# Graph attention and three graph convolutions: two-part fp16 factors held in row halves in place of three-part bf16 factors over 96 rows

**Profile.** The page is one execution under the profiler, slowest core; times in us unless marked ns, Lnnn a source line. Parts: engine busy times, 40 slices in busy tenths (PEclk is TensorE's granted clock), DMA queues, the critical chain, the costliest instruction groups (busy, mean ns, idle before and its releaser), DMA issues.

```text
span 856.4 us, 12708 instructions; the slowest of 8 cores (850.1 to 857.1 us)
## 1 busy us (share of the span) xinstructions
PE 782.2 (91%) x4341; PEld 356.9 (42%) x4341; DVE 675.6 (79%) x1640; ACT 500.0 (58%) x896; POOL 238.4 (28%) x230
## 2 busy tenths in 40 slices
PE   6468869999999999999999999999999998999994
PEld 3244434444444444444444444444434333555542
DVE  3279999999999999999999999999968885202024
ACT  2245647777767777677776777767678877100100
POOL 3002433334333343323433244333333320000000
PEclk9997989999999999999999999999999999999997
DMA  9999643444434344643444444442123200000001
GB/s 146 197 155 197 172 134 95 119 117 118 118 106 112 112 118 128 143 115 101 119 116 118 116 111 118 112 118 84 48 71 81 84 25 1 1 2 1 2 13 24
DMA packets 36282, 82.71 MB, mean 97 GB/s; under 512 B 13802, under 2 KB 17706, under 8 KB 36218
## 3 DMA queue, kind: packets, MB, share of 16 engines
q1 hardware_dynamic: 36218, 81.91, 38.8%
HBM read 78.82 MB, written 3.07 MB: 96 GB/s over the span
## 4 chain that ended last, share of the span: by engine, by line
PE 62%; DVE 25%; ACT 5%; DMA 4%; issue 3%; SPq 1%; DVEq 0%; ACTq 0%
PE pO L626 13%; PE pB L724 11%; PE pB L598 10%; PE pB L617 8%; DVE pA L833 6%; PE pA L568 6%; DVE pB L868 5%; DVE M3S L817 3%; PE pB L613 3%; DVE misc L833 2%; ACT pB L1135 2%; DMA scratch<-M3S 2%; ACT E L1143 2%; DVE pA L822 2%; PE misc L568 1%
## 5 line engine op out<-in xcount | busy, mean ns | idle before, releaser
L1143 ACT ACTIVATE E<-pB 125x500 f32<-125x500 f32 x538 | 306.6, 589 | 56.2 <-PE pB L617 50.2
L868 DVE SCALAR_TENSOR_TENSOR pB<-pB,MT 125x500 f32<-125x500 f32 x347 | 244.5, 711 | 16.2 <-PE pB L598 16.1
L833 DVE CUSTOM_DVE_ANT_0 pA<-pA,M 125x500 f32<-125x500 f32 x350 | 234.7, 680 | 16.5 <-PE pA L568 16.3
L617 PE MATMUL pB<-FQ,FO 97*125 97x500 bf16 x538 | 204.4, 380 | 11.8 <-DVE pB L868 11.8
L598 PE MATMUL pB<-FS,FO 96*125 96x500 bf16 x538 | 208.4, 387 | 7.4 <-DVE M3S L817 1.8
L1135 ACT ACTIVATE pB<-pB 125x500 f32<-125x500 f32 x191 | 110.0, 576 | 108.3 <-PE pB L598 108.3
L1268 POOL TENSOR_SCALAR M<-A 125x1000 bf16<-125x1000 f32 x72 | 73.8, 1024 | 336.7 <-PE pB L617 218.2
L626 PE MATMUL pO<-E,VA 125*17 125x500 f32 x1152 | 148.7, 588 | 0.7 <-ACT E L1143 0.7
L568 PE MATMUL pA<-FO,FS 96*125 96x500 bf16 x350 | 137.5, 393 | 2.1 <-DVE M3S L817 2.1
L598 PEld LDWEIGHTS pB<-FS,FO 96*125 96x125 bf16 x538 | 73.3, 136 | 84.8 <-ACT E L1143 62.0
L1278 POOL TENSOR_SCALAR MT<-AT 125x1000 bf16<-125x1000 f32 x72 | 73.7, 1024 | 112.4 <-issue 106.8
(11 more groups left out here) (126 smaller groups left out, 598.9 us busy)
## 6 DMA issues: line engine op xcount, KB each, us to landing
A<-in_adj SPq DMA_DIRECT2D x72, 437.5 KB
AT<-in_adj_turned SPq DMA_DIRECT2D x72, 437.5 KB
A<-in_adj SPq DMA_DIRECT2D x72, 50.8 KB
AT<-in_adj_turned SPq DMA_DIRECT2D x72, 50.8 KB
scratch<-M3S SPq DMA_DIRECT2D x6, 375.0 KB, 9.9
FO<-scratch SPq DMA_DIRECT2D x18, 125.0 KB, 4.6
FS<-scratch SPq DMA_DIRECT2D x6, 312.5 KB, 16.3
E<-in_x_turned SPq DMA_DIRECT2D x2, 375.0 KB, 6.0
```

The costliest lines, as they stand in the source:

```text
L617: mm(bank_b(u)[0:P, 0:C], FO[0:KX, h, P * i:P * i + P], FQ[:, k % 2, h, :], start=False, stop=True, skip_group_check=True).then_inc(sx_ful ...
L833: v.tensor_tensor_reduce(pu, pu, M16[:, p % 3, C * a:C * a + C], 1.0, NEG, ALU.add, ALU.max, cm[:, p // NJ % 2, h, at:at + 1]).then_inc(ma ...
L868: v.scalar_tensor_tensor(out=pu, in0=pu, scalar=0.0, op0=ALU.max, in1=MT[:, e % RING, i % 2, :], op1=ALU.add).then_inc(relu_done, 1)
L1143: nc.scalar.activation(place_e(u), bank_b(u)[0:P, 0:C], ACT.Exp, scale=0.2).then_inc(exp_done, 1)
```

**Timings so far.**

| | before |
|---|---|
| time, median of 3 runs (lowest, highest) | 862.82 us (859.03, 891.79) |
| span of the profiled execution | 856.4 us |
| spans of the 8 cores in it | 850.1 to 857.1 us |
| PE busy | 782.2 us (91%) |
| DVE busy | 675.6 us (79%) |
| ACT busy | 500.0 us (58%) |
| POOL busy | 238.4 us (28%) |
| DMA, mean rate | 97 GB/s |

**Task.**

```python
feats = einsum('bnf,hfo->bhno', h, kernel)
f_self = einsum('bnf,hfd->hbnd', h, attention_kernel)
f_other = einsum('bnf,hfd->hbdn', h, attention_kernel_2)
scores = einsum('hbnd,hbdm->hbnm', f_self, f_other)
masked = a_h * scores
masked = where(masked >= 0, masked, 0.2 * masked) / sqrt(16)
masked = masked + where(a_h == 0, -1e9, 0)
attn = softmax(masked, axis=-1) * where(a_h == 0, 0, 1)
node_features = relu(einsum('bhnm,bhmo->bhno', attn, feats) + bias)
x = layernorm(x + node_features)
...
... three times, relu after the first two
M = matmul(A, einsum('bnc,oc->bno', X, Wm))
X = M + einsum('bnc,oc->bno', X, Ws) + b
...
x = layernorm(x + X)
```

**Patch.** The factors become two fp16 parts (high and low) in three blocks of 16 rows, with one row for the shift: 49 rows. They are made in SBUF: the projection's weights are laid out so that the blocks come out in place, ScalarE writes the high part, a product with a diagonal of minus ones takes it off the projection in PSUM, and the rest is written again; the round trip through DRAM is gone. Two heads stand in one slot, one in rows 0 to 48 and one in rows 64 to 112. A second pair of slots holds the same factors with the halves exchanged, filled by DMA from SBUF to SBUF, so that the two halves of a first-pass unit can use different rows. The shift of a chunk of 500 queries gets into `FQ` as a row by products with `Z`, in place of transposes and copies per tile. PSUM is split 2 / 5 / 1: two banks for first-pass halves and small things, five for items, one for results. Where ScalarE takes the relu, the mask is added by two products over 64 and 61 rows. ScalarE now takes the relu of 5 items in 8 (before: 3) while first-pass halves are left, and of 1 in 8 after (before: 2). The units that run ahead are 52 instead of 60 and none is copied. The order on PE, DVE and ACT is written out for groups of 8 items, and most small steps on a finished chunk move to GpSimd (`node_step`, with a power instead of square root and reciprocal).

```diff
...
-PART_S = (0, 0, 1, 1, 0, 2)
-PART_O = (0, 1, 0, 1, 2, 0)
-KS = 6 * D
-KX = KS + 1
...
-AHEAD = 60
...
-MOVED = (1, 4, 5)
-MOVED_TAIL = (1, 5)
...
+KH = 3 * D + 1
+SHIFT_ROW = 2 * D
+BLOCKS = (0, D, SHIFT_ROW + 1)
+KR = 64 + KH
+SHIFT_SCALE = 1024.0
+LOWEST = -(2.0 ** 24)
...
+LEAD = 52
+LEAD_HALVES = 2 * LEAD
...
+TAIL = (HALVES - LEAD_HALVES) // GROUP_HEADS
+A_BANKS, B_BANKS = 2, 5
+E_ITEMS = 2
...
+VECTOR_HEADS = (0, 2, 4)
+VECTOR_HEADS_TAIL = (0, 1, 2, 3, 4, 5, 6)
+TAIL_EVENTS = ((TAIL + 1, ("bound", 0, 0)), (TAIL + 4, ("bound", 1, 0)), (TAIL + 6, ("nodes", 0, 0)),
+               (TAIL + 12, ("nodes", 1, 0)))
...
+FIRST = ((0, 0, 0), (1, 0, 0), (1, 0, 1), (0, 1, 0), (1, 1, 0), (1, 1, 1))
+MADE = (FIRST + ((1, 0, 2), (1, 0, 3), (1, 1, 2), (1, 1, 3), (1, 0, 4), (1, 0, 5), (1, 1, 4), (1, 1, 5),
+                 (0, 0, 1), (0, 1, 1), ("values", 0), ("values", 1), ("values", 2))
...
-        FO = sb("FO", [KX, H, N], BF16)
-        FS = sb("FS", [KX, H, N], BF16)
-        FQ = sb("FQ", [KX, 2, H, C], BF16)
...
+        FO = sb("FO", [128, 4, NP], F16)
+        FS = sb("FS", [128, 4, NP], F16)
+        FQ = sb("FQ", [128, 2, 2, C], F16)
...
-        pA = psum("pA", [128, 2, 512], F32)
-        pB = psum("pB", [128, 2, 2, 512], F32)
+        xTv = E[0:F + 1, :, :].rearrange("p s c -> p (s c)")[:, 0:N]
+        assert N <= 4 * PIECE
...
+        pA = psum("pA", [128, A_BANKS, 512], F32)
+        pB = psum("pB", [128, B_BANKS, 512], F32)
         pO = psum("pO", [128, 512], F32)
...
-            def store_parts(c):
-                sp.wait_ge(low_done, c + 1)
-                apart(sp)
-                sp.dma_start(scr_v[:, :, C * c:C * c + C], parts[:, c % 4, :, :]).then_inc(scr_out[c], 16)
...
+            def copy_factor(n):
+                e, which, c = COPIES[n]
+                if e < len(FIRST):
+                    sp.wait_ge(first_made, e + 1)
+                else:
+                    sp.wait_ge(made, e + 1 - len(FIRST))
+                apart(sp)
+                cols = slice(C * c, C * c + C)
+                for half in range(2):
+                    sp.dma_start(factor(which)[rows_of(1 - half), 2:4, cols],
+                                 factor(which)[rows_of(half), 0:2, cols]).then_inc(copied[n], 16)
+            sp.dma_start(wqk[0:F, :, :], qk).then_inc(w_in, 16)
...
+            def project(e):
+                which, slot, c = MADE[e]
+                bank_made(e)
+                pe.wait_ge(xv_in[min(c, 2)], 16)
+                later = e >= len(FIRST)
+                mm(made_bank(e)[:, 0:C], wqk[:, 2 * (1 - which) + slot, :], xTv[:, C * c:C * c + C], start=True,
+                   stop=not later, skip_group_check=later).then_inc(proj_full, 1)
+            def take_low(e):
+                which, slot, c = MADE[e]
+                pe.wait_ge(high_done, splits(e))
+                mm(made_bank(e)[0:KR, 0:C], minus_low[0:KR, which, 0:KR], factor(which)[0:KR, slot, C * c:C * c + C],
+                   start=False, stop=True, skip_group_check=True).then_inc(low_full, 1)
+            def project_values(e):
...
+            def lead_units(n):
+                t, jp = piece_at(n // PIECE_UNITS)
+                h = n % PIECE_UNITS
+                width = P if t % CT == CT - 1 else 128
...
+                for a in range(2):
+                    for m in (n, n + 1):
+                        if a == 0 and m >= 3:
+                            pe.wait_ge(max_done, m - 2)
+                        half = m % 2
+                        done = mm(lead_bank(m)[0:width, a, 0:C], FS[rows_of(half), h // 2, P * t:P * t + width],
+                                  FO[rows_of(half), h // 2, PIECE * jp + C * a:PIECE * jp + C * a + C],
+                                  start=True, stop=True)
+                        if a == 1:
+                            done.then_inc(sn_full, 1)
...
+                slot = slot_of(h, a)
+                mm(ring_bank(("half", j, 0))[:, 0:C], FS[rows_of(a), slot, P * t:P * t + 128],
+                   FO[rows_of(a), slot, PIECE * jp + C * a:PIECE * jp + C * a + C], start=True, stop=True
+                   ).then_inc(sn_full, 1)
...
+            def query_into(bank, k, slot):
+                mm(bank[0:KR, 0:C], quarter[0:KR, 0:KR], FS[0:KR, slot, C * k:C * k + C], start=True, stop=False,
+                   skip_group_check=True)
+                for t in range(CT):
+                    last = mm(bank[0:KR, P * t:P * t + P], Z[:, k % 2, t, slot, 0:KR], shift16[0:P, 0:P],
+                              start=False, stop=(t == CT - 1), skip_group_check=True)
...
+            def scores_b(u):
+                while begun["scores"] <= min(u, HEADS - 1):
+                    v = begun["scores"]
+                    i, k, h = keys_of(v)
+                    if v < B_BANKS - 1:
+                        pe.wait_ge(max_done, LEAD - 2 + v // 2)
+                    elif v == B_BANKS - 1:
+                        pe.wait_ge(made, len(MADE) - len(FIRST))
+                    else:
+                        pe.wait_ge(exp_done, v - B_BANKS + 1)
+                    mm(bank_b(v)[:, 0:C], FO[rows_of(h % 2), h // 2, P * i:P * i + 128],
+                       FS[rows_of(h % 2), h // 2, C * k:C * k + C], start=True, stop=True).then_inc(sm_full, 1)
...
+            def mask_other(u):
+                while begun["other_mask"] <= min(u, HEADS - 1):
+                    v = begun["other_mask"]
+                    if not on_vector(v):
+                        e, i, half = v // GROUP_HEADS, keys_of(v)[0], 1 - v % 2
+                        pe.wait_ge(mt_ready, e + 1)
+                        pe.wait_ge(relu_act, relus(v, False))
+                        mm(bank_b(v)[0:P, 0:C], ident16[key_rows(half), 0:P], MT[key_rows(half), e % RING, i % 2, :],
+                           start=False, stop=False, skip_group_check=True).then_inc(half_masked, 1)
...
+            def exponent_b(u):
+                while begun["exponent"] <= min(u, HEADS - 1):
+                    v = begun["exponent"]
+                    i, k, h = keys_of(v)
+                    if v % CHUNK in (0, 2):
+                        queries_wait(pe, k, h // 2)
+                    if on_vector(v):
+                        pe.wait_ge(relu_done, relus(v, True))
+                    else:
+                        mask_own(v)
+                    mm(bank_b(v)[:, 0:C], FO[rows_of(h % 2), h // 2, P * i:P * i + 128],
+                       FQ[rows_of(h % 2), k % 2, h // 2, :], start=False, stop=True, skip_group_check=True
+                       ).then_inc(sx_full, 1)
...
+            def group(g):
+                u = GROUP_HEADS * g
+                j = u + LEAD_HALVES
+                mask_own(u - 2)
+                mask_other(u - 1)
+                exponent_b(u - 3)
+                exponent_b(u - 2)
+                half_a(j + 1)
+                scores_b(u)
+                scores_b(u + 1)
+                mask_own(u - 1)
+                half_a(j + 2)
+                exponent_b(u - 1)
+                values_b(u - 8)
+                scores_b(u + 2)
+                scores_b(u + 3)
+                half_a(j + 3)
+                mask_other(u + 1)
+                exponent_b(u)
+                half_a(j + 4)
+                mask_own(u + 1)
+                exponent_b(u + 1)
+                exponent_b(u + 2)
+                mask_other(u + 3)
+                scores_b(u + 4)
+                scores_b(u + 5)
+                half_a(j + 5)
+                mask_own(u + 3)
+                exponent_b(u + 3)
+                scores_b(u + 6)
+                half_a(j + 6)
+                scores_b(u + 7)
+                values_b(u - 4)
+                exponent_b(u + 4)
+                half_a(j + 7)
+                mask_other(u + 5)
+                mask_other(u + 6)
+                half_a(j + 8)
+                mask_own(u + 5)
...
-                mm(bank_b(u)[0:P, 0:C], FO[0:KS, h, P * i:P * i + P], FS[0:KS, h, C * k:C * k + C],
-                   start=True, stop=True).then_inc(sm_full, 1)
...
+                    v.scalar_tensor_tensor(out=Z[:, k % 2, t % CT, :, SHIFT_ROW::64],
+                                           in0=mx[:, :].rearrange("p (s a) -> p s a", a=2), scalar=5.0, op0=ALU.mult,
+                                           in1=mx[:, :].rearrange("p (s a) -> p s a", a=2), op1=ALU.max
+                                           ).then_inc(shift_done, 1)
...
+                half_a(j + 2)
+                shift_in(g, 0)
+                relu_b(u + 2)
+                half_a(j + 3)
+                shift_in(g, 1)
+                half_a(j + 4)
+                relu_b(u + 4)
+                half_a(j + 5)
+                nodes_in(g)
+                half_a(j + 6)
+                half_a(j + 7)
+                half_a(j + 8)
+                half_a(j + 9)
+                relu_b(u + 8)
...
+                exp_b(u - 4)
+                exp_b(u - 3)
+                exp_b(u - 2)
+                relu_b(u + 1)
```

(132 more changed lines are left out.)

1208 lines of the change are left out of this document (568 added, 640 removed).

**Forecast.** The prediction took VectorE and TensorE together to bound the kernel for most of its span. It summed 85 us ahead, 466 us groups, 70 us tail, 150 us convolutions and 5 us to 776 us, plus 4 us: 780 us, range 752 to 825 us.

**Effect.** New time over old: 0.9075, so faster.

The changed kernel takes 780.48 us (median of 4 runs, 779.49 to 780.62) against 861.09 us before: a ratio of 0.9075, 95% interval 0.9055 to 0.9096. It is 9% faster. One of the four executions of the kernel before, at 891.79 us, was in a slower state of the chip; ratios are taken from the others, so they are not exactly the quotient of the medians.

A forecast was written before the change was run, and what follows sets the result against it.

The forecast's parts named there:

- TensorE and VectorE bound the kernel together, TensorE with 7.8 us of 8.85 us.: Kernel before, 140 to 600 us: both engines bound it; TensorE needs 7.8 us, VectorE nearly all of 8.85 us per eight items.
- Two relus moved off VectorE, halves overlapping: then ScalarE sets 7.9 us per eight items.: Groups: VectorE falls to 6.8 us, TensorE needs 5.6 to 7 us, ScalarE sets about 7.9 us; 59 groups take 466 us.
- the rival: Groups: row halves do not overlap, a group takes 9.3 us, the kernel ends at 865 us; no separate chance given.
- the step that names ScalarE: Groups: ScalarE's 13 operations make 7.4 us, so it sets about 7.9 us per eight items with some waiting.
- The units ahead start at 20 us and end near 85 us, at 1.2 us each.: Before the groups: factors made in place let maxima begin near 20 us; 52 units at 1.2 us end near 85 us.
- the mis-sized term: Stage before the groups: 52 units ahead at 1.2 us each, ending near 85 us.
- Tail 70 us, convolutions 150 us.: After the groups: 70 us of tail, of which the change gains about 8 us, and 150 us of convolutions.
- The 4 us that the prediction added: Whole kernel: 4 us added to the sum for a lower clock where TensorE idles.
- what was added for span and clock: Whole kernel: 5 us between the span and the metric, and 4 us for a lower clock where TensorE idles.

**Why the prediction was right.**

780 us were predicted and 780.48 us measured. The mechanism was right, one step was wrong, and the terms missed by up to 26 us to either side.

The main cause of the outcome: in the long stage in which both passes run together, many of TensorE's products now run at the same time as another one, in the other row half (rows 0 to 48 and 64 to 112). With the half products replaced by whole ones and everything else of the change kept, the kernel took 836.96 us; with them 780.48 us. Eight items went from 8.86 us before to 8.52 us without the overlap and to 7.47 us with it. The overlap is thus worth 56.5 us of the 81 us. It was measured with the new balance in place, and needs it: VectorE is busy 7.15 us per eight items with three relus, and with its old five it would need an estimated 8.4 us, at 0.63 us each. The balance put alone into the kernel before brought nothing (862.33 us). The Trainium skill, "TensorEngine Tiling (Array Packing)", Key Properties, says that different tiles can work in parallel; the trace agrees, with two 49-row products of 0.38 us both starting at 303.85 us.

**"TensorE and VectorE bound the kernel together, TensorE with 7.8 us of 8.85 us."** The bound was right: in the kernel before each of the two was busy 444 us of 460. The size was too small. Giving ScalarE five relus in eight there took VectorE from 444 to 393 us, but brought two mask products more per eight items to TensorE, which was then busy all 460 us, and left the time at 862.33 us. Products do not always follow at 0.21 us: in the kernel before 269 of 1277 steps between neighbouring 500-column products (values left out) took 0.24 to 0.29 us. The steps over 0.29 us, in which TensorE waits, held only 0.55 us of waiting per eight items, not the microsecond that 7.8 us of 8.85 us would leave; after the two mask products more it was 0.06 us.

**"Two relus moved off VectorE, halves overlapping: then ScalarE sets 7.9 us per eight items."** That the halves overlap came as forecast; the rival, that they do not and the kernel ends at 865 us, is refuted. But the step that names ScalarE failed. With its relu on only half the columns ScalarE had 42 us less to do in 400 us and the kernel took 779.58 us, the same within the intervals. With VectorE's relus on half the columns it took 773.16 us. So VectorE sets the group, and TensorE comes 0.14 us behind; only part of its products find a partner (195 of 760 steps between neighbouring 49-row products are at most 0.02 us). A group of eight items takes 7.47 us where 7.9 us were forecast, and 59 of them 440 us where 466 us were forecast.

**"The units ahead start at 20 us and end near 85 us, at 1.2 us each."** The start was right (17.7 us, where the kernel before began at 37 us). The end was 102 us: a unit took 1.62 us. This is the mis-sized term, by 17 us. The timeline from 45 us on, in order of start:

```profile
45.02 1.24 DVE L977 CUSTOM_DVE_ANT_0 pB<-pB,M 125x1000 f32<-125x1000 f32 x1
45.51 0.62 PE L502 MATMUL pO<-FO,minus_low 113*113 113x500 f16 x1
...
46.06 0.60 PE L565 MATMUL pA<-FO,FS 49*128 49x500 f16 x1
46.06 0.59 PE L565 MATMUL pB<-FO,FS 49*128 49x500 f16 x1
...
46.45 0.62 PE L565 MATMUL pA<-FO,FS 49*128 49x500 f16 x1
46.45 0.62 PE L565 MATMUL pB<-FO,FS 49*128 49x500 f16 x1
...
47.00 2.03 PE L495 MATMUL pO<-E,wqk 65*128 65x500 f32 x2
47.11 1.21 DVE L977 CUSTOM_DVE_ANT_0 pA<-pA,M 125x1000 f32<-125x1000 f32 x1 [0.80 <-PE pB L565]
...
49.39 0.60 PE L565 MATMUL pB<-FO,FS 49*128 49x500 f16 x1
```

VectorE waits from 46.3 to 47.1 us, because two fp32 projections of the factors (2.03 us), the subtraction of the high part and the four score products are all in TensorE's one queue. The score products come again 3.33 us later (46.06 and 49.39), and four of them serve two units, so a unit takes 1.66 us here. By their durations all of them are at the lower clock level, 1.2 GHz: 0.57 to 0.68 us per score product (median 0.62 us), where the groups have 0.37 to 0.38 us. Up to 115 us not one score product is as short as those. Making the factors in place freed the queue from the DRAM round trip and put the projections between the score products instead. That the low level comes from the 49 rows was tried and fell: with products over rows 0 to 112, 98 of the 104 in this stage stayed above 0.59 us and the stage grew by 11 us. Why the clock rises so late stays open.

**"Tail 70 us, convolutions 150 us."** The two together were forecast as 220 us and took 237 us, of which 128 us are convolutions, as before. The tail, 104 items, is no faster than the old one of 120 (108.8 against 105.4 us from the last half to the first convolution product): between 560 and 600 us the granted clock is 0.74. With whole products in groups and tail this stretch was 5.5 us shorter (103.3 against 108.8 us) at a granted clock of 0.95 instead of 0.83. Here the halves cost something, with a lower clock beside them. The 4 us that the prediction added for this were too few.

Measured less predicted, the terms are +17 us for the stage ahead (102 against 85), -26 us for the groups (440 against 466), +17 us for tail and convolutions (237 against 220) and -7 us for what was added for span and clock (2 against 9). They add up to 1 us. The direction and the main mechanism were right; that the sum came within 1 us is luck, since errors of 17 and 26 us cancelled.

**The rest, 24 us.** Without the overlap the kernel still beats the old one by 24 us. In the profiles 16.5 us of that lie before the groups. A group is 0.34 us shorter than the old 8.86 us, 20 us over 59 groups, but the two groups more take 18 us of that back; tail and convolutions give 3 us. The balance isn't it, as it brings nothing in the kernel before. The traces show where most of the 0.34 us lie. With the new balance in the old kernel, TensorE has the same 29 score and mask products per eight items as the new kernel without the overlap, and is nearly the whole chain of waits in both. But of the old kernel's steps between neighbouring 500-column products (values left out) 360 of 1386 take 0.24 to 0.29 us, and only 7 of 1262 of the new one's; beyond 0.21 us each, they add up to 0.32 us per eight items. What makes them longer was not tested. The weights differ, in their loads (minimum/median/maximum; the old kernel with the new balance, then the new one without the overlap):

```profile
L568 PEld LDWEIGHTS pA<-FO,FS x350: 132/137/231, 124.9 to 628.1; 96*125 96x125 bf16 x175
```

```profile
L606 PEld LDWEIGHTS pA<-FO,FS x472: 95/98/152, 102.2 to 603.6; 113*128 113x128 f16 x158
```

Weights of 125 columns took 0.137 us to load and those of 128 columns 0.098 us (medians). Whether that, the fifth item bank, the written order or the shift by chunk shortens the steps was not separated.

**What to carry to other kernels.**

Where TensorE sets the time and a contraction has at most 64 rows, put two independent products into the two row halves and into different banks, and write the order so that they stand side by side; keep whole and half products apart. Test which engine sets the time by taking work off one engine alone, and look at what the edit adds to the others: in the kernel before VectorE and TensorE were equally busy, and moving two relus off VectorE brought nothing, as each of them put a mask product on TensorE. Two changes can be worth something only together. Change the balance of engines and the written order together: two relus moved back, with TensorE's order left as it was, cost 280 us, in part at a granted clock of 0.68.

**What the runs showed of the hardware.**

- Two products of 49 rows and 500 columns, one in rows 0 to 48 and one in rows 64 to 112, started at the same time and lasted 0.38 us each; products of 113 rows started 0.21 us apart at the closest and lasted 0.37 us.
- A mask product of 61 or 64 rows started 0.31 us after a score product of 113 rows, and a score product 0.36 us after a pair of mask products, where score products of 113 rows follow each other at 0.22 us. In the run that mixed the two eight items took 10.77 us, and 8.52 us with whole products only.
- From 20 to 100 us the granted clock reads 1.00, but the 49-row products have a median of 0.62 us. Those of 0.59 to 0.62 us come again between 560 and 600 us, beside ones of 0.37 to 0.38 us, and there the granted clock reads 0.74. So from 20 to 100 us the durations show the level of 1.2 GHz, while the clock row shows full speed. The Trainium skill, "TensorE: Matmul & The Clock Gate", Seeing it yourself, warns that the events of the clock gate in a trace are unreliable; these rows agree.
